# Output experts of a mixture FFN as seven block products instead of eight, and norms turned by DMA

## The edit

The output of 27 of the 32 slots of each FFN (slots 1 to 27) is computed by another scheme. A pair of token tiles (`pair` and `pair + 2`), two halves of the experts and two halves of the output columns make 2 x 2 blocks, and seven block products of 4 matmuls each replace eight. For that VectorE computes four sums of token blocks for each pair (S1 to S4) and four differences of weight blocks for each head (T1 to T4; T3 is written in place of B12). Each product is added into X from its own bank when it is done; three banks are used for a pair's seven products, two of which go on accumulating after they were read. The contexts of these slots are multiplied by the reciprocal sums before they are turned. The value experts are accumulated group by group instead of both groups in turn. Slots 0 and 28 to 31 keep the groups of 8 matmuls. The second and third layernorm are turned into XN by DMA transposes from the Sync engine's queue instead of by TensorE and VectorE. Banks are assigned by when they come free.

```diff
+SEVEN = range(1, NSL - 4)
+NSEV = len(SEVEN)
+
+PRODUCTS = (
+    ("chain", "A11", "B11", (0, 0)),
+    ("alone", "A12", "B21", (0, 0)),
+    ("chain", "S2", "T2", (0, 1)),
+    ("tail", "S1", "T1", (1, 1)),
+    ("chain", "S3", "T3", (1, 1)),
+    ("tail", "S4", "B22", (0, 1)),
+    ("chain", "A22", "T4", (1, 0)),
+)
+LAST_OF = {"S2": 2, "S1": 3, "S3": 4, "S4": 5, "T2": 2, "T1": 3, "T4": 6}
+COMB = {"S1": 1, "S3": 2, "S2": 3, "S4": 4}
+WDIFF = {"T1": 1, "T2": 2, "T4": 3, "T3": 4}
+
...
+def seven_products(m):
+
+    if m == NSL - 5:
+        at = {"n": 2.0, "g0": 6.0, "s0": 6.1, "g1": 8.0, "s1": 11.5}
+        p0 = (6.2, 6.9, 7.6, 8.3, 9.0, 9.7, 10.4)
+        p1 = (11.1, 11.8, 12.5, 13.2, 14.0, 14.8, 15.6)
+    else:
+        at = {"n": 1.0, "g0": 3.6, "s0": 4.2, "g1": 5.0, "s1": 9.4}
+        p0 = (4.7, 5.4, 6.3, 7.1, 8.1, 9.1, 10.0)
+        p1 = (10.6, 11.4, 12.4, 13.3, 14.3, 16.2, 15.2)
+    items = [(at["n"], ("norm", m), 0), (at["g0"], ("gated", m, 0), 0), (at["s0"], ("comb", m, 0), 0),
+             (at["g1"], ("gated", m, 1), 0), (at["s1"], ("comb", m, 1), 0)]
+    for pair, keys in enumerate((p0, p1)):
+        items += [(key, ("w", m, pair, k), 1) for k, key in enumerate(keys)]
+    return items
+
+
...
+def weight_differences(n):
+
+    h, q4 = n // 4, n % 4
+    if n == 1:
+        return [(10.0, ("diff", 0, "T1"), 0), (11.0, ("diff", 0, "T2"), 0), (13.0, ("diff", 0, "T4"), 0)]
+    if n == 2:
+        return [(1.4, ("diff", 0, "T3"), 0)]
+    if q4 == 0 and 0 < h < H - 1:
+        return [(14.4, ("diff", h, "T1"), 0), (15.5, ("diff", h, "T2"), 0)]
+    if q4 == 1 and 0 < h < H - 1:
+        return [(0.6, ("diff", h, "T4"), 0), (1.4, ("diff", h, "T3"), 0)]
+    return []
+
+
...
-    NSL - 1: ((2, "h0"), (5, "s4"), (7, "s5"), (8, "t0"), (9, "p0"), (9, "s6"), (10, "t1"), (11, "p1"),
-              (11, "s7"), (12, "t2"), (12, "v1"), (13, "p2"), (14, "t3"), (15, "p3")),
+    NSL - 1: ((2, "h0"), (5, "s4"), (7, "s5"), (9, "s6"), (11, "s7"), (12, "v1")),
...
-HAND_PE = ("o5 o6 T0 o7 O0 g0 O1 k0 O2 k1 O3 t4 O4 q0 t5 O5 q1 t6 O6 t7 O7 t8 v0 t9 v1 t10 g1 t11 g2 "
-           "t12 t13 t14 t15 g3").split()
...
+HAND_PE = "o5 o6 T0 o7 O0 g0 O1 k0 O2 k1 O3 O4 q0 O5 q1 O6 O7 v0 v1 g1 g2 g3".split()
...
+            def turn_tile(ln, i):
+                sp.wait_ge(S.ln_xst, ln * NT + i + 1)
+                S.normed[i % 4].on(sp.e.dma_start_transpose(XNT(i), LNT(ln, i)))
...
+            def output_product(f, m, pair, k):
+                chain, a, w, _ = PRODUCTS[k]
+                b = BANK["w", m, pair, chain]
+                pe.wait_ge(S.gctx, SL(f, m) * 4 + 2 * pair + 2)
+                weights_landed(P.last(("fo1", f, m // 4)))
+                if a in COMB:
+                    pe.wait_ge(S.comb, (SEV(f, m) * 2 + pair) * 4 + COMB[a])
+                if w in WDIFF:
+                    pe.wait_ge(S.tw, (f * (H - 1) + m // 4) * 4 + WDIFF[w])
+                pe.wait_bank(freed, b)
+                first = k in (0, 1, 3)
+                for x in range(4):
+                    last = mm(PSB[b], tokens_part(a, pair)[:, x, :], weight_part(f, m // 4, w)[:, x, :],
+                              first and x == 0, x == 3)
+                S.o_ps.on(last)
+                freed[b] = (S.o_ev, OC(f, ("w", m, pair, k)))
 
...
+                ring = 3 if ln == 1 else 4
+                if ln == 0 or i < ring and ln == 1:
+                    act.wait_ge(S.ln_tp, ln * NT + max(0, i - 3))
+                else:
+                    before = (ln - 1) * NT + i - ring
+                    act.wait_ge(S.normed[before % 4], before // 4 + 1)
...
+            def normalize_context(f, n):
                 m = SL(f, n)
                 dve.wait_ge(S.sums, m + 1)
                 S.rc.on(v.reciprocal(RC(n), SUMS(n)))
+                dve.wait_ge(S.rc, m + 1)
+                dve.wait_ge(S.cs, m + 1)
+                if m > 1:
+                    dve.wait_ge(*turned(m - 2))
+                S.nctx.on(v.tensor_tensor(
+                    CTXT(n).rearrange("p (t c) -> p t c", t=4), CF[:, :].rearrange("p (t c) -> p t c", t=4),
+                    RC(n).rearrange("p (t o) -> p t o", o=1).to_broadcast([128, 4, 128]), ALU.mult))
...
+            def combine_tokens(f, m, pair):
+                dve.wait_ge(S.gctx, SL(f, m) * 4 + 2 * pair + 2)
+                first = (SEV(f, m) * 2 + pair) * 4
+                for name, a, b, op in (("S1", "A21", "A22", ALU.add), ("S3", "A11", "A21", ALU.subtract),
+                                       ("S2", "S1", "A11", ALU.subtract), ("S4", "A12", "S2", ALU.subtract)):
+                    if m > 1 or pair:
+                        dve.wait_ge(S.o_ps, OC(f, ("w", *before_pair(m, pair), LAST_OF[name])))
+                    for source in (a, b):
+                        if source in COMB:
+                            dve.wait_ge(S.comb, first + COMB[source])
+                    S.comb.on(v.tensor_tensor(tokens_part(name, pair), tokens_part(a, pair), tokens_part(b, pair), op))
...
+            def weight_difference(f, h, name):
+                first = (f * (H - 1) + h) * 4
+                a, b = {"T1": ("B12", "B11"), "T2": ("B22", "T1"), "T4": ("B21", "T2"), "T3": ("B22", "B12")}[name]
+                last = P.last(("fo0" if name == "T1" else "fo1", f, h))
+                for k in range(4):
+                    dve.wait_ge(S.landed[k], (last - k + 3) // 4)
+                if name == "T3":
+                    dve.wait_ge(S.tw, first + WDIFF["T1"])
+                    if h == 0:
+                        dve.wait_ge(S.o_ps, slot_done(f, 0))
+                elif h > 0:
+                    dve.wait_ge(S.o_ps, OC(f, ("w", 4 * h - 1, 1, LAST_OF[name])))
+                if b in WDIFF:
+                    dve.wait_ge(S.tw, first + WDIFF[b])
+                S.tw.on(v.tensor_tensor(weight_part(f, h, name), weight_part(f, h, a), weight_part(f, h, b),
+                                        ALU.subtract))
+
             def out_add(f, n, j):
...
+            def add_product(f, m, pair, k):
+                chain, _, _, (hi, dh) = PRODUCTS[k]
+                ti = (m % 4) * 4 + pair + 2 * hi
+                dve.wait_ge(S.o_ps, OC(f, ("w", m, pair, k)))
+                for k0 in range(7):
+                    if PRODUCTS[k0][3] == (hi, dh) and OC(f, ("w", m, pair, k0)) < OC(f, ("w", m, pair, k)):
+                        dve.wait_ge(S.o_ev, OC(f, ("w", m, pair, k0)))
+                x = X[:, ti * D + dh * 512:ti * D + (dh + 1) * 512]
+                S.o_ev.on(v.tensor_tensor(x, PSB[BANK["w", m, pair, chain]], x, ALU.add))
...
```

More of the change, by code:

```diff
@@ L63 @@
     "gt_ps", "gt_ev", "qk_ps", "qk_ev", "qk0_ev", "v_ps", "vacc", "vh", "s_ps", "es", "ctx_ps",
-    "twos", "sums", "cs", "tt_ps", "rc", "gctx", "o_ps", "o_ev",
+    "twos", "sums", "cs", "tt_ps", "rc", "nctx", "gctx", "comb", "tw", "o_ps", "o_ev",
     "g1_ps", "g1_ev", "kp_ps", "qp_ps", "vp_ps", "gp_ps", "pq_ev", "vev",
@@ new lines, in weight_differences, with woven @@
+def weight_differences(n):
[9 more added lines that the diff above has]
+    return []
+def woven(n, ahead, close):
+    items = weight_differences(n)
+    if n - 1 in SEVEN:
+        items += [p for p in seven_products(n - 1) if p[0] < 16]
+    if n - 2 in SEVEN:
+        items += [(key - 16, g, cost) for key, g, cost in seven_products(n - 2) if key >= 16]
+    items.sort(key=lambda p: p[0])
+    if not ahead:
+        return [(int(key), g) for key, g, _ in items]
+    unit = (2 * (len(ahead) + len(close)) + 14) / 16
+    placed, t, ahead = [], 0.0, list(ahead)
+    for key, g, cost in items:
+        while ahead and t + 1 <= key * unit:
+            placed.append((min(15, int(t / unit)), ahead.pop(0)))
+            t += 2
+        placed.append((min(15, int(t / unit)), g))
+        t += cost
+    for g in ahead + close:
+        placed.append((min(15, int(t / unit)), g))
+        t += 2
+    return placed
@@ L151, in slot_groups @@
             close = [("q", h + 1, 3)]
[L152 to L155, removed]
-    else:
[L157 to L168, removed]
+    if n - 1 in SEVEN:
+        placed = woven(n, ahead, close)
+    elif n == 1:
+        out = [("o", 0, j) for j in range(8)]
+        rest = ahead[12:]
+        groups = ahead[:12]
+        for j in range(8):
+            groups += out[j:j + 1] + rest[j:j + 1]
+        placed = [(k * 16 // len(groups), group) for k, group in enumerate(groups)]
+        placed = ([p for p in placed if p[0] < 7] + [(7, ("turn", 0))] + [p for p in placed if p[0] >= 7])
+        placed += [(2, ("gt", 2)), (3, ("gt", 3)), (3, ("twos", 1))]
+        placed += [(int(key), g) for key, g, _ in weight_differences(1)]
+    else:
+        placed = [(0, g) for _, g in woven(n, [], [])]
+        placed += [(at, ("o", n - 2, j)) for at, j in zip((0, 0, 1), range(5, 8)) if n > NSL - 3]
+        placed += [(3, ("turn", n - 1))]
+        placed += [(at, ("o", n - 1, j)) for j, at in enumerate((4, 6, 9, 11, 14))]
     for at, step in NORM_AHEAD.get(n, ()):
```

(139 more changed lines are left out.)

90 lines of the change are left out of this document (50 added, 40 removed).

## The computation

```python
x = x + 0.5 * ffn(layernorm(x))
x = x + gated_linear_attention(layernorm(x))
x = x + 0.5 * ffn(layernorm(x))
# ffn: H = 8 heads, E = 8 experts, P = 128
gate_v = get_sel_gate(x, sel_v_w, rs)   # 2 of 8 experts, as a dense gate
gate_o = get_sel_gate(x, sel_o_w, rs)
q = jnp.einsum('bsd,hpd->bhsp', x, q_w)
k = jnp.einsum('bsd,hpd->bhsp', x, k_w)
xv = jnp.einsum('bsd,hedp->bshep', x, v_w)
v = jnp.einsum('bshep,bshe->bhsp', xv, gate_v)
att = softmax(jnp.einsum('bhqp,bhkp->bhqk', q, k) * SCALE)
ctx = jnp.einsum('bhqk,bhkp->bqhp', att, v)
weighted = ctx[:, :, :, None, :] * gate_o[..., None]
out = jnp.einsum('bshep,hepd->bsd', weighted, o_w)
```

## Baseline

| | before |
|---|---|
| time, median of 3 runs | 2864.09 us (2863.54 to 2864.76) |
| the profiled execution's own time | 2864.13 us |
| its span, slowest core (core 6) | 2862.5 us |
| TensorE busy | 2797.1 us, 98% |
| TensorE weight loads (overlap) | 1462.2 us, 51% |
| VectorE busy | 1583.3 us, 55% |
| ScalarE busy | 874.6 us, 31% |
| GpSimd busy | 399.9 us, 14% |
| granted clock, mean of a core | 0.994 to 0.996 |
| chain that ended last | TensorE 92%, VectorE 3%, DMA 2% |

### Its profile

How to read it: one execution, slowest core, us unless ns; L and a number is a source line. 1 busy time by engine, 2 the same in 40 slices (tenths; PEclk the granted TensorE clock), 3 DMA queues, 4 the chain that set the end, 5 groups by cost and what they waited for, 6 DMA issues and landing times.

```text
span 2862.5 us, 51146 instructions; the slowest of 8 cores (2857.4 to 2862.5 us)
## 1 busy us (share of the span) xinstructions
PE 2797.1 (98%) x17300; PEld 1462.2 (51%) x17300; DVE 1583.3 (55%) x3894; ACT 874.6 (31%) x1492; POOL 399.9 (14%) x666
## 2 busy tenths in 40 slices
PE   6999999999999999999999899999999999999999
PEld 5445555555555555455665544555555555555544
DVE  5854545554555545357776685454545455554534
ACT  4122222222222222345663412222222222222232
POOL 2311111111111010300201031111111111100000
PEclk8999999999999999999999999999999999999999
DMA  9264343343434230730413124434333343323134
GB/s 178 30 100 66 53 71 64 62 71 63 69 46 63 54 63 32 103 77 1 45 16 42 21 37 91 71 51 69 64 66 66 64 71 64 55 53 52 38 75 151
DMA packets 181531, 180.91 MB, mean 63 GB/s; under 512 B 95648, under 2 KB 168864, under 8 KB 173088
## 3 DMA queue, kind: packets, MB, share of 16 engines
q0 software_dynamic: 132224, 84.98, 25.7%
q10 hardware_dynamic: 10720, 70.03, 6.6%
q1 hardware_dynamic: 38336, 22.62, 3.6%
HBM read 245.47 MB, written 8.91 MB: 89 GB/s over the span
## 4 chain that ended last, share of the span: by engine, by line
PE 92%; DVE 3%; DMA 2%; issue 2%; ACT 1%; SPq 0%; DVEq 0%; ACTq 0%; POOL 0%; POOLq 0%
PE psp L653 75%; PE psb L653 8%; PE pbt L653 8%; DMA GFMH<-fsel_t 1%; DMA QKW<-fk_t 1%; DVE ARN L1482 0%; DMA CTXF<-GOTM 0%; DMA X<-x 0%; ACT QH L1138 0%; PE pbt L665 0%; DVE VACC L1312 0%; DVE XN L1208 0%; DVE VH L1397 0%; ACT EXPT L1076 0%; DVE VACC L1187 0%
## 5 line engine op out<-in xcount | busy, mean ns | idle before, releaser
L1335 DVE SCALAR_TENSOR_TENSOR X<-psp,RCS,X 128x512 f32<-128x512 f32 x512 | 383.7, 750 | 686.8 <-PE psp L653 686.6
L1076 ACT ACTIVATE CTXH<-psb 128x512 bf16<-128x512 f32 x512 | 305.3, 598 | 859.9 <-PE psb L653 858.0
L1076 ACT ACTIVATE EXPT<-psb 128x512 bf16<-128x512 f32 x512 | 304.0, 597 | 809.4 <-PE psb L653 808.4
L653 PE MATMUL psp<-WB,ARN 128*128 128x512 bf16 x1792 | 421.0, 381 | 5.6 <-DVE ARN L1325 4.5
L1312 DVE SCALAR_TENSOR_TENSOR VACC<-psp,GTM,VACC 128x128 f32<-128x128 f32 x1536 | 420.0, 342 | 1.9 <-DVE VACC L1312 1.4
L653 PE MATMUL psp<-WA,XN 128*128 128x512 bf16 (+1 forms) x2048 | 415.6, 352 | 2.9 <-DVE VACC L1312 2.3
L653 PE MATMUL psp<-ARN 128*128 128x512 bf16 x1536 | 361.8, 379 | 2.4 <-DVE ARN L1325 2.2
L1309 DVE TENSOR_SCALAR VACC<-psp,GTM 128x128 f32<-128x128 f32 x512 | 173.8, 348 | 288.1 <-PE psp L653 276.3
L653 PE MATMUL psp<-WB,XN 128*128 128x512 bf16 x1280 | 299.1, 379 | 1.3 <-DVE VACC L1312 1.3
L653 PE MATMUL psp<-ARN,XN 128*128 128x512 bf16 x1280 | 297.8, 379 | 1.0 <-DVE VACC L1312 1.0
L653 PEld LDWEIGHTS psp<-WA,XN 128*128 128x128 bf16 x2048 | 199.2, 98 | 173.3 <-issue 5.5
(11 more groups left out here) (159 smaller groups left out, 2507.6 us busy)
## 6 DMA issues: line engine op xcount, KB each, us to landing
ARN<-gsc ACTq DMA_DIRECT2D x64, 1024.0 KB, 5.0
WA<-fv POOLq DMA_DIRECT2D x96, 128.0 KB, 4.3
WB<-fo POOLq DMA_DIRECT2D x96, 128.0 KB, 4.4
ARN<-fo POOLq DMA_DIRECT2D x96, 128.0 KB, 4.5
ARN<-fv POOLq DMA_DIRECT2D x80, 128.0 KB, 4.9
WB<-fv POOLq DMA_DIRECT2D x80, 128.0 KB, 4.5
WA<-fo POOLq DMA_DIRECT2D x64, 128.0 KB, 4.3
y<-X SPq DMA_DIRECT2D x15, 512.0 KB, 3.4
```

Source lines behind the costliest of these rows:

```text
L653: return pe.e.matmul(out, lhsT, rhs, start=start, stop=stop, skip_group_check=True)
L1076: S.es.on(act.e.activation(ES(r), BS[r % 2], AF.Exp, scale=SCALE_FFN))
L1335: S.o_ev.on(v.scalar_tensor_tensor(x, PSB[BANK["o", n, j]], RC(n)[:, j // 2:j // 2 + 1], x, ALU.mult, ALU.add))
```

## Timing with the edit

New time over old: 1.0084, so slower.

The change made the kernel slower: 2890.69 us, median of four executions, against 2864.43 us for the kernel before on the same chip. The ratio is 1.0084, 95% interval 1.007 to 1.0098. The forecast was 2781 us. In some executions of either kernel the cores of one die show a lower granted clock and the time is some per cent longer; these are in the medians but not in the ratios, and a difference between two kernels is worked out from their ratios to the kernel before.

A forecast was written before the change was run, and what follows sets the result against it. The prediction took TensorE to bound the kernel: 2864 us before, minus 93 for removed output matmuls, plus 10 for waits, norms even, gives 2781 us, 8 in 10 between 2764 and 2812.

The forecast's parts named there:

- TensorE bounds the kernel; the change removes 93 us of matmuls from the path: Output matmuls: 8 of 64 go in each of 54 slots, 432 x 0.216 = 93 us, all on the path.
- The norms come out even, give or take 10 us: Two norms by DMA: some 15 us of TensorE transposes saved, first groups after them delayed; even, give or take 10 us.
- VectorE goes from 20 to 29.5 us a slot: Adds, token sums, weight difference and normalisation raise VectorE to some 29.5 of 36.8 us a slot, about 94% in dense slots.
- TensorE waits 10 us in all: TensorE waits at times on banks and adds: 0.2 us a slot, more in dense ones, 10 us in all.
- The clock: In the FFNs TensorE was taken as busy all the time at the full clock.
- The way to the other side: VectorE, nearly full, delays each of 756 products 0.15 us on average, 113 us in all: 2884 us; chance of slower 0.07.
- twice the size as a longer delay: A 128x512 turn lands after 4.3 us; a norm tile, twice as large, delays first groups of linear attention and second FFN.

## Review

### Why the prediction was wrong

The prediction was that seven products instead of eight take 93 us off TensorE, that the turned norms come out even, that VectorE's added work costs 10 us of waits, and that the kernel ends at 2781 us. It ended at 2890.7, after 2864.4 before.

**The main cause** is a dependency that the change put into the path of every slot of block products. The contexts are now normalised on VectorE before the DMA turns them, so the turn waits for VectorE's list. In the 20 slots looked at it started 2.1 to 5.4 us after the copy of the context, where it was 0.1 us before the change (0.6 in one slot). In two of a head's four slots the other matmul groups did not cover this: TensorE, for which the first product had also been placed two groups earlier, stood without work for 2.6 to 4.0 us in the slot that works the first output of a head, and for 1.3 to 2.6 us in the slot that projects the next head's q and k. With the same work on every engine, but with the turn issued straight after the copy (the contexts then go in not normalised), the kernel took 2829.0 us, 0.987 of the kernel before instead of 1.008: 61 of the 110 us by which the forecast was missed are this one wait and what the clock loses behind it. No kernel was run that turns the contexts early and still normalises them, so this is the cost of the late turn and not the gain of a finished remedy.

**Step by step.**
- *TensorE bounds the kernel; the change removes 93 us of matmuls from the path.* This held. Twenty slots ran 4,321 matmuls instead of 4,483, and when the turn was direct and most of VectorE's block sums and differences was cut, they took 741.0 us, against 763.6 before and 729 by the count.
- *The norms come out even, give or take 10 us.* This held: turned by DMA in the kernel before, they gave 2860.7 us, 4.6 us less. TensorE waits 16 us for turned tiles there (9.7 us the longest) and is rid of 256 turns, an estimated 15 us, and of their waits.
- *VectorE goes from 20 to 29.5 us a slot.* Nearly so, 19.6 to 27.7 us (391.4 and 553.5 us in 20 slots): a sum of 0.42 us was dearer than the 0.35 assumed, an add of 0.69 cheaper than 0.75, and a weight difference of 1.22 cheaper than 1.4. In its fullest slots VectorE was 80 to 82% busy, not 94%.
- *TensorE waits 10 us in all.* This is the step that failed. TensorE idled 159.6 us instead of 65.4, 94 us more. The normalisation was priced as 0.6 us of VectorE's time; it was not asked what it stands between. It stands between a copy and a DMA of 4 us, in a list that VectorE works in order, behind adds, weight differences of 1.22 us and a value tile. With the differences cut to almost nothing the turn still came 4.3 us after the copy, since the value tile ahead of it waited for TensorE.
- *The clock.* The prediction took it as full. On the slowest core it fell from 0.994 to 0.982, which is (0.018 x 2890) - (0.006 x 2862) = 35 us of full-speed time lost.

**The balance** of the two profiled spans: -93 for the products and -15 (estimated) for the turns of the norms, +94 of idling, +35 of clock, which makes +21; measured are +27.7. Some 7 us are not accounted for. The two spans are of different cores (6 and 1), each the slowest of its execution.

**The way to the other side** that was named, VectorE nearly full and each product 0.15 us late, has nearly the right time (2884 us) by luck, and mostly the wrong mechanism. Taking 87 us of token sums from VectorE gained 8 us, and cutting the weight differences 9 us. The loss was not spread evenly over 756 products: 27 of the 32 us that TensorE idled in 20 slots fell into the two slots of a head named above. With the direct turn in place the same two cuts gained 23 us more (2829.0 to 2805.4), so VectorE's work is the second cause. Whether it costs more there than behind the late turn is not shown. Moving all of a slot's output work later by 3.5 us, which gives the late context its time, gained about 29 us (two executions only) and lost the rest to adds that now met the weight differences at the slot's end.

What is left between 2805 and 2781 us was not tested. With the direct turn and both cuts TensorE still idled 99.1 us in all, 34 us more than before where the forecast had 10. Waits for gated contexts are 16.1 us of it (6.7 before) and waits for adds into X 8.0 (none before). One of the former is 5.3 us long; it lies in the last slots of an FFN, which have no value or projection groups to fill it (4.0 us in the kernel before).

**The clock behind a wait.** In the changed kernel TensorE had nothing to do from 621.75 to 624.90 us, before a slot's first product. In windows of 2 us around this wait it shows TensorE idle, then at half clock (0.50, the level of 1.2 GHz) until about 631 us:

```profile
622.00:624.00 2.00, 0.00 (x0) 0.00 (x0) 1.07 (x2) 0.44 (x1) 0.80 (x2) 0.98 1.04 127
624.00:626.00 2.00, 1.10 (x3) 0.44 (x4) 1.90 (x8) 0.00 (x0) 0.80 (x2) 0.50 0.99 108
626.00:628.00 2.00, 2.00 (x6) 0.76 (x5) 1.90 (x5) 0.00 (x0) 0.53 (x1) 0.50 0.96 94
628.00:630.00 2.00, 2.00 (x7) 0.64 (x5) 0.99 (x2) 0.00 (x0) 1.06 (x2) 0.50 0.85 102
630.00:632.00 2.00, 2.00 (x15) 1.27 (x14) 1.13 (x5) 0.60 (x1) 0.90 (x2) 0.81 1.00 128
```

The wait cost 3.15 us. The half clock behind it cost some 3 us more (an estimate: 6 us of work at half speed), while TensorE counts as busy: 6 or 7 matmuls in 2 us instead of the 14 that the kernel before shows at these times. The Trainium skill, "TensorE: Matmul & The Clock Gate", section "What's actually happening", says that the clock is halved or full by how busy TensorE has lately been. The trace agrees for this wait: the clock fell from 1.00 to 0.50 while TensorE was idle and was full again by 631 us. With the direct turn no wait in the 20 slots was over 2 us and the clock stayed at 1.00 in each of them.

### What to carry to other kernels

Price a new operation by what waits for it, not only by its duration: an operation of 0.69 us, put on VectorE between a copy and a DMA, cost 61 us in this kernel, because it stood behind other work in that engine's list, some of it waiting for TensorE itself. When an engine has less to do, the work that used to hide a latency is less too; see which groups lie between the moment data are asked for and the moment they can be there, and move both together. And an engine's load is not the wait that it causes: 87 us less work on VectorE gained 8 us, while the same work in the same list, with the DMA no longer waiting for it, gained 61 us.

### What was unexpected of the hardware

The clock does not fall after each wait of the same length. A wait of 3.58 us in the changed kernel, before a first product at 315.33 us, left the granted clock at 1.00, and one of 2.60 us, before a first product at 933.86 us, was followed by 4 us at 0.63 and 0.51:

```profile
314.00:316.00 2.00, 0.67 (x4) 0.34 (x5) 1.90 (x7) 0.00 (x0) 0.70 (x2) 1.00 0.80 97
...
934.00:936.00 2.00, 2.00 (x7) 0.75 (x6) 1.79 (x6) 0.00 (x0) 1.32 (x3) 0.63 0.64 87
936.00:938.00 2.00, 2.00 (x6) 0.73 (x5) 1.95 (x4) 0.00 (x0) 0.86 (x3) 0.51 1.09 124
```

The clock's loss was thus between nothing and some 3 us for waits that look alike.

A DMA turn of a norm tile of 128x1024 lands no later than one of a context of 128x512. The median from issue to landing in the changed kernel:

```profile
CTXF<-GOTM SPq DMA_TRANSPOSE x62, 4.2
XN<-VH SPq DMA_TRANSPOSE x14, 3.3
XN<-GTM SPq DMA_TRANSPOSE x10, 3.6
XN<-EXPT SPq DMA_TRANSPOSE x4, 4.1
XN<-CTXH SPq DMA_TRANSPOSE x4, 4.0
```

The first line is the contexts (4.3 us in the kernel before), the others are the norm tiles. Twice the data land in 3.3 to 4.1 us against 4.2; the prediction had taken twice the size as a longer delay.
